# A two-layer graph network on one core: query products moved ahead of the turning of x, and the third sharing of maxima moved to the last query group

### What does this kernel compute?

```python
h = relu(layernorm(x))                                    # x: 4096 x 512
q = h @ Wq.T + bq;  k = key @ Wk.T + bk;  v = value @ Wv.T + bv
scores = (q @ k.T) / 4096**0.5 * adj                      # adj: 4096 x 4096, zeros and ones
scores = where(abs(scores) < 1e-5, -1e9, scores)
x = x + (softmax(scores) @ v) @ Wm.T + bm
h = relu(layernorm(x))
x = x + adj @ (h @ weight) + bias
```

### What does the change do?

On TensorE `query_products(k)` goes ahead of `turn_x(k + 2)`. The turning of the maxima moves from ahead of block 0 of its group to behind block 0, and the third sharing (keys and values) from group 6 to group 7, the last; its spreading stays ahead of block 2, while that of the second sharing moves to ahead of block 3. On ScalarE the root and the normalising of group k + 2 go behind the second eviction of group k, and the scan of the values goes to the end of a group's step; `upper_keys` of the first four tiles goes behind the first two evictions of group 7, and `split_upper(0)` behind all four. On VectorE `row_terms(k)` goes to the end of step k, from the start of step k + 1, and `norm_scales` ahead of `lower_h`; the scale for the second weight is made in step 5 in place of step 6.

```diff
--- before.py
+++ after.py
@@ -771,7 +771,8 @@
 
             pe.wait_ge(weight_evacuated, item[0])
 
-            SHARED_AT = {3: (2, 4, 5), NG - 2: (3, 2, 4)}
+            SHARED_AT = {3: (2, 4, 5), NG - 1: (3, 2, 4)}
+            SHARED_AHEAD_OF = {3: DB - 1, NG - 1: DB - 2}
 
             def query_products(k):
                 if k < DMA_TURNED:
@@ -782,11 +783,11 @@
                 if k == 0:
                     pe.wait_ge(weight_hi, 1)
                     pe.wait_ge(weight_lo, 1)
-                if k in SHARED_AT:
-                    pe.wait_ge(q32_made, DB * k)
-                    turn_maxima(*SHARED_AT[k])
                 for o in range(DB):
-                    if o == DB - 2 and k in SHARED_AT:
+                    if o == 1 and k in SHARED_AT:
+                        pe.wait_ge(q32_made, DB * k)
+                        turn_maxima(*SHARED_AT[k])
+                    if k in SHARED_AT and o == SHARED_AHEAD_OF[k]:
                         share_maxima(*SHARED_AT[k])
                     if k:
                         pe.wait_ge(q32_made, DB * k + o - 3)
@@ -811,9 +812,9 @@
                         last = pe.transpose(bank(s)[:, a * P:(a + 1) * P], xg[k % 2][:, s, a * P:(a + 1) * P], ident32[:])
                     last.then_inc(hT_made, 1)
             for k in range(NG - 1):
+                query_products(k)
                 if k >= 2 and k + 2 < NG:
                     turn_x(k + 2)
-                query_products(k)
 
 
             def turn_key(t):
@@ -1073,26 +1074,33 @@
                 act.activation(q32[:, o % 2, :], bank(4 + o), ACT.Identity, bias=cq[:, o:o + 1],
                                scale=col(S_Q)).then_inc(q32_made, 1)
 
-            for k in range(NG - 1):
-                if DMA_TURNED <= k + 2 < NG:
-                    upper_h(k + 2)
-                if 0 < k < NG - 2:
-                    bound_values(k + 2)
+            query(0, 0)
+            query(0, 1)
+            bound_values(2)
+            bound_root(2)
+            query(0, 2)
+            root(group(3))
+            normalise(group(3))
+            query(0, 3)
+            upper_rows(3)
+            for o in range(DB):
+                query(1, o)
+            bound_values(3)
+            bound_root(3)
+            for k in range(2, NG - 1):
+                if DMA_TURNED <= k + 1:
+                    upper_h(k + 1)
                 query(k, 0)
-                if k == 0:
-                    bound_values(k + 2)
+                query(k, 1)
                 if k + 2 < NG:
-                    bound_root(k + 2)
-                if k + 3 < NG:
-                    root(group(k + 3))
-                query(k, 1)
-                if k + 3 < NG:
-                    normalise(group(k + 3))
-                if k + 3 < DMA_TURNED:
-                    upper_rows(k + 3)
+                    root(group(k + 2))
+                    normalise(group(k + 2))
                 query(k, 2)
                 query(k, 3)
-                if k == 3:
+                if k + 2 < NG:
+                    bound_values(k + 2)
+                    bound_root(k + 2)
+                if k == 4:
                     act.wait_ge(w2_scaled, 1)
                     act.activation(w2hl[:, :, 0, :], w232, ACT.Copy, scale=col(G_W2)).then_inc(weight_hi, 1)
 
@@ -1112,12 +1120,13 @@
                 for v in tiles:
                     act.wait_ge(value_product, v + 1)
                     act.activation(VV[:, v, 0, :], value_bank(v), ACT.Copy, scale=VALUE_SCALE).then_inc(value_hi, 1)
+            query(NG - 1, 0)
+            query(NG - 1, 1)
             act.wait_ge(scales_made, 2)
-            act.wait_ge(q_product, DB * (NG - 1))
             upper_keys(range(GT))
+            query(NG - 1, 2)
+            query(NG - 1, 3)
             split_upper(0)
-            for o in range(DB):
-                query(NG - 1, o)
             upper_keys(range(GT, 2 * GT))
 
 
@@ -1379,25 +1388,27 @@
             row_terms((0, 1))
             layernorm(group(2))
             norm_scales(group(2))
+            row_terms(group(2))
             lower_rows(2)
 
             def query_step(k):
-                row_terms(group(k - 1))
                 layernorm(group(k))
-                if k == 6:
+                if k == 5:
+                    spread_maxima(4, 5, 2)
+                norm_scales(group(k))
+                if k == 5:
                     copy_maxima(4, 5, 2)
                     powers_below(wch, 4, 5, G_W2)
                     dve.tensor_copy(fl[:, 7:8], fl[:, 4:5]).then_inc(w2_scaled, 1)
                 if k > DMA_TURNED:
                     lower_h(group(k - 1))
-                norm_scales(group(k))
                 scans(k - 3)
+                if k < NG - 1:
+                    row_terms(group(k))
                 if k < DMA_TURNED:
                     lower_rows(k)
             for k in range(3, NG):
                 query_step(k)
-                if k == 5:
-                    spread_maxima(4, 5, 2)
                 if k == 4:
                     dve.wait_ge(weight_evacuated, 15)
                     dve.wait_ge(wvm_in, 48)
```

### What did one profiled run look like?

How to read it: one execution, slowest core, us unless ns; L and a number is a source line. 1 busy time by engine, 2 the same in 40 slices (tenths; PEclk the granted TensorE clock), 3 DMA queues, 4 the chain that set the end, 5 groups by cost and what they waited for, 6 DMA issues and landing times.

```text
span 2071.4 us, 29199 instructions
## 1 busy us (share of the span) xinstructions
PE 2040.3 (99%) x11217; PEld 1111.3 (54%) x11217; DVE 1456.5 (70%) x2125; ACT 842.0 (41%) x1038; POOL 169.6 (8%) x136
## 2 busy tenths in 40 slices
PE   8799999999999999999999999999999999999999
PEld 4345444444444444444444444444444478888888
DVE  5885678877877787778777877787775864444443
ACT  5665454644555455545554555455543410000000
POOL 0461000000000000000000000000000101111110
PEclk9999999999999999999999999999999999999999
DMA  8967737666456645664566456645656445555551
GB/s 265 308 224 224 204 82 193 156 163 184 137 147 166 183 137 147 165 184 136 147 166 184 136 148 165 185 135 147 166 160 193 115 99 123 129 136 134 129 124 39
DMA packets 561842, 329.44 MB, mean 159 GB/s; under 512 B 489344, under 2 KB 489344, under 8 KB 557696
## 3 DMA queue, kind: packets, MB, share of 16 engines
q1 hardware_dynamic: 561792, 328.79, 58.7%
HBM read 139.99 MB, written 67.11 MB: 100 GB/s over the span
## 4 chain that ended last, share of the span: by engine, by line
PE 94%; DVE 4%; ACT 1%; issue 0%; DMA 0%; SPq 0%; DVEq 0%; ACTq 0%
PE ps L880 32%; PE ps L869 32%; PE ps L956 19%; PE ps L933 4%; PE ps L860 3%; PE ps L799 2%; DVE work_region L1315 1%; PE ps L719 1%; PE ps L726 1%; DVE stats L1292 1%; ACT work_region L1018 1%; PE ps L826 1%; DVE key_region L1440 0%; DVE key_region L1327 0%; DVE work_region L1445 0%
## 5 line engine op out<-in xcount | busy, mean ns | idle before, releaser
L880 PE MATMUL ps<-key_region,work_region 128*128 128x512 f16 x3072 | 670.5, 379 | 3.2 <-DVE work_region L1508 3.2
L869 PE MATMUL ps<-value_region,work_region 128*128 128x512 f16 x3072 | 668.3, 379 | 0.5 <-DMA work_region<-work_region 0.5
L880 PEld LDWEIGHTS ps<-key_region,work_region 128*128 128x128 f16 x3072 | 300.4, 98 | 365.7 <-issue 3.6
L869 PEld LDWEIGHTS ps<-value_region,work_region 128*128 128x128 f16 x3072 | 300.5, 98 | 363.2 <-DMA work_region<-work_region 1.0
L1508 DVE SCALAR_TENSOR_TENSOR work_region<-ps,r_s,work_region 128x512 f32<-128x512 f32 x256 | 190.2, 749 | 154.2 <-PE ps L880 145.5
L1134 ACT ACTIVATE work_region<-work_region 128x1024 f32<-128x1024 f32 x128 | 134.8, 1053 | 350.7 <-DVE work_region L1475 350.7
L1680 DVE SCALAR_TENSOR_TENSOR work_region<-ps,sc,work_region 128x256 f32<-128x256 f32 (+3 forms) x112 | 84.1, 751 | 226.1 <-PE ps L956 226.0
L1481 DVE TENSOR_TENSOR work_region<-work_region 128x1024 f16<-128x1024 f32 x128 | 156.0, 1220 | 80.0 <-ACT work_region L1152 80.0
L956 PE MATMUL ps<-key_region,work_region 128*128 128x256 f16 x1792 | 198.2, 273 | 0.0
L956 PEld LDWEIGHTS ps<-key_region,work_region 128*128 128x128 bf16 x1792 | 175.3, 98 | 20.3
L1140 ACT ACTIVATE work_region<-work_region,nbias,sc 128x1024 f32<-128x1024 f32 x128 | 158.5, 1238 | 52.4 <-DVE nbias L1501 52.4
(11 more groups left out here) (159 smaller groups left out, 1454.2 us busy)
## 6 DMA issues: line engine op xcount, KB each, us to landing
work_region<-in_adj_dram SPq DMA_DIRECT2D x32, 2048.0 KB, 8.4
adj_scr<-work_region SPq DMA_DIRECT2D x128, 256.0 KB, 2.6
work_region<-in_L_gnn_value_dram SPq DMA_DIRECT2D x10, 1024.0 KB, 9.3
work_region<-in_x_dram SPq DMA_DIRECT2D x8, 1024.0 KB, 7.9
value_region<-in_L_gnn_key_dram SPq DMA_DIRECT2D x8, 1024.0 KB, 9.4
q_scr<-work_region SPq DMA_DIRECT2D x8, 1024.0 KB, 5.2
work_region<-q_scr SPq DMA_DIRECT2D x32, 256.0 KB, 8.0
work_region<-in_x_dram SPq DMA_DIRECT2D x32, 256.0 KB, 3.8
```

Of the source, the lines that this page charges most:

```text
L869: last = pe.matmul(bank(6 + b), pT[m][:, lh * (SC // P) + k, :], VV[:, (SC // P) * m + k, rh, :], start=(m == 0 and k == 0 and i == 0), st ...
L880: last = pe.matmul(bank(n % 4), qT[s[1]][:, lh, a, :], KT[:, rh, a, n * D:(n + 1) * D], start=(i == 0), stop=(i == 3 * DB - 1))
```

### How fast was the old version?

| | us |
|---|---|
| median of 3 runs | 2078.68 |
| lowest, highest | 2077.67, 2079.16 |
| the profiled execution's own time | 2073.14 |
| its span | 2071.4 |
| TensorE matmul (PE) busy | 2040.3 (99%) |
| VectorE (DVE) busy | 1456.5 (70%) |
| ScalarE (ACT) busy | 842.0 (41%) |
| GpSimd (POOL) busy | 169.6 (8%) |

### What was predicted before the run?

TensorE's waits in the query stage were taken as the bound, with VectorE limiting the gain: 11 to 12 us gained, less 4 us for the late third sharing, left 7.5 us, so 2071.2 us, range 2064 to 2077.5 us.

### Did it help?

Change in run time: +0.13%.

The changed kernel takes 2080.74 us (median of 22 runs, 2077.1 to 2082.41), the kernel before 2078.03 us (median of 22 runs beside it, 2075.39 to 2079.16): 1.0013 times as long, 95% interval 1.0007 to 1.0019, so 1.5 to 3.9 us slower. 7.5 us less were forecast.

A forecast was written before the change was run, and what follows sets the result against it.

The forecast's parts named there:

- 9.3 us for normalised x: TensorE's waits in front of the turning in the query stage, 6.2 us of it once; the change could take all away.
- 4.4 us for evictions: TensorE's waits for evictions of query blocks in the query stage; the change could take most of them away.
- what it gains here reaches the end nearly whole: From about 129 us on TensorE hardly waits, so time gained in the query stage should reach the end nearly whole.
- The low clock: Granted clock of 0.71 in the stretch with the long wait; the change could take away some 2 us of it.
- the 6.2 us wait: TensorE's one long wait for normalised x in front of a turning, part of the 9.3 us.
- The gain of 11 to 12 us: Query stage: of at most about 15 us of waits and low clock, 11 to 12 us gained, as VectorE limits it.
- VectorE's busy share: VectorE is busy 9.66 us of 10 in the long-wait stretch; its work does not shrink, so it limits the gain.
- The late third sharing as a cost: Last query group: later scales delay the value tiles; 4 us taken for it, with the waits of the key turnings.
- its sum of durations to the transposed values: Spreading, scales, keys, evictions, splits and transposition end 23 us after the last group's start; first value tile previously 19.9 us.
- The way to be slower that the prediction named: VectorE and loads keep the query stage's length, only 2 us gained, late scales cost 6 us: 2083 us; slower 0.08.

### Why was the prediction wrong?

The direction and the size were missed: 2071.2 us was forecast with a range up to 2077.5, and 2080.74 us was measured. Point by point:

1. **What bounds the stage: right in the main.** The prediction said that TensorE has all the work that counts, that it waits 9.3 us for normalised x and 4.4 us for evictions, and that what it gains here reaches the end nearly whole. Both waits are gone after the change. Not all of a gain reaches the end: from the first value tile to the end the two traces with the old order of the query groups took 1897.7 and 1898.4 us, the five with the new order 1899.8 to 1900.9 us. One score chunk makes 1.5 to 1.7 us of that: it took 4.26 to 4.44 us with the new order and 2.75 us with the old one, behind the same wait of 3.16 us, for a reason that no run shows. The low clock that the prediction placed in the stretch with the 6.2 us wait (75.7 to 81.9 us) cost its time behind that wait: the 16 turnings there took 3.67 us, and 1.94 us at a granted clock of 1.00.

2. **The gain of 11 to 12 us: this is the step that failed.** In the traces the stretch from the first query group to the last went from 103.8 to 100.9 us, 2.9 us. The waits named were taken away, but two of 5.3 and 5.9 us came in their place, each with slow matmuls behind it (granted clock 0.66 and 0.82 in the ten us with the waits, 1.00 in the ten us ahead of each). The prediction sized the gain by VectorE's busy share, 9.66 of 10 us, and did not walk through the new order of ScalarE and VectorE to see which instruction stands ahead of the one that TensorE will want. The larger wait is ScalarE's: the change put the scan of the values ahead of the upper parts of the turned x, where the split of the second weight stood already. The load of those values arrived 4.72 us after ScalarE had come to it, scan and split took 3.9 us more, and the turned x had to lie in PSUM for 8.6 us. VectorE added 3.1 us, as the change had also put the normalising scales, which wait for ScalarE's root, ahead of the lower parts. With the scan and the split moved behind the upper parts, and nothing else, the changed kernel took 2076.2 us in place of 2080.7, 0.9988 times the kernel before (0.9979 to 0.9997), and the stretch 92.8 us, 11.0 us less than before. The trace thus reaches the forecast once this obstacle is away, but it is of that kernel's fastest execution; by the ratios, an estimate, the new order is then worth 6 to 7 us (2.5 us under the kernel before, and 4.2 us for the late sharing that it still carries).

3. **The other wait, 5.3 us for the maximum of the second weight: real in the trace, worth nothing alone.** The change turns this maximum in group 3, which TensorE now reaches sooner, while VectorE makes it behind four row terms of the new step. Made one step earlier it left the time at 1.0013 times that of before (0.8 to 4.6 us more by the interval), since 2.0 and 4.0 us of other waits appeared in the same group. Together with the moved scan the kernel took 2072.8 us (0.9971, 0.9960 to 0.9982), and of the 4.0 us wait 2.4 were left.

4. **The late third sharing as a cost: right in kind, too small.** The prediction gave it 4 us; its sum of durations to the transposed values (23 us behind the start of the last group) was met, with the lower split at 3.25 us for 2.35 and the transposition at 4.70 for 5.47, but that was not the path: the first value tile started 3.2 us behind the transposed values, and in the kernel before 7.5 us behind them. TensorE waited before it, for VectorE's lower parts of keys 4 to 7, which stand behind the lower split of the values, and then ran at the low clock: the first value tile came at 26.2 us in place of 19.9, and from the start of the last group to the end 8.7 us were added. Put on the kernel before by itself, the late sharing added 7.1 us to that stretch and 4.2 us to the time by the ratio (interval 2.3 to 6.0 us). So the price is 4 us by the repeated runs and 7 to 9 us by single traces; the two are not reconciled here, and the profiled execution of the kernel before was 4.9 us under its median.

5. **The way to be slower that the prediction named, 2 us gained and 6 us lost, came near in size**, at 2080.7 us where it said 2083. A slower kernel got a chance of 0.08. Its reason, VectorE and the loads keeping the stage at its length, was wrong: the same loads and the same work of VectorE allowed 92.8 us when ScalarE's order was changed.

6. **The two halves of the change are not independent.** The gain of the new order and the cost of the late sharing were added up as if the sharing could have stayed where it was. With the third sharing put back in group 6 the kernel took 2080.9 us (1.0017, 1.0008 to 1.0026): the tail got its 6.6 us back and the stage lost 6.3, because TensorE waited 4.28 us in group 6 for maxima that VectorE had not yet made. TensorE was moved forward against VectorE; VectorE's last maxima were not.

The main cause of the measured 2.7 us: a stage that gained 2.9 us where 11 to 12 were forecast, because ScalarE waited for a value load ahead of work that TensorE needed (moving the scan, with the weight's split, took off 4.5 us by the medians, 8.1 us in the stage of the trace), against a late third sharing that costs 4.2 us by itself.

### What carries over to other kernels?

When one engine's work is moved forward, write down for every wait that it will now meet which instructions stand ahead of the releaser on its own engine, and what the first of them waits for; a busy share says nothing on that. A scan that waits for a load belongs behind the instructions that free a buffer, not ahead of them. A side computation with a serial chain (maxima, scales) has a latest place in the stream, and moving the main stream forward without it turns that place into a wait: look for the place in which its inputs are ready, and for what then comes late behind it.

### What did the runs show of the hardware?

- Of a wait of 5 us of TensorE, the price was more than the wait: the 16 turnings behind the 5.94 us wait took 3.65 us, behind 0.26 us of idle time 1.94 us; two blocks behind the 5.29 us wait took 7.11 us where two blocks behind no wait took 5.35. The Trainium skill ("TensorE: Matmul & The Clock Gate", on oscillation in real kernels) tells of matmuls that start at half clock behind idle gaps of TensorE; the trace agrees, with a granted clock of 0.66 from 90 to 100 us.
- Waits of 2.7 us were followed by slow matmuls too (16 turnings 3.26 us, the score chunk behind them 3.40 in place of 2.75 us), while a wait of 3.16 us ahead of a score chunk was followed by 2.75 us in the kernel before and in the same kernel with the late sharing alone, and by 4.26 to 4.44 us in the five kernels with the new order. The length of one wait did not decide it in these traces.
- The products of the weights, which no kernel here changes, ended at two different times: the first query product started at 50.0 us in two traces and at 52.5 to 53.1 us in the five others. The granted clock from 30 to 40 us parts them in the same way: 0.94 in the two, 0.70 to 0.86 in the five. Part of the difference between two single traces is of that kind, so spans were compared from that product on.
